# Attention over a masked context: mask placement on VectorE, the maximum blocks moved up by one, and the order of rows in the key and query transfers

**Trace summary.** The page is one execution under the profiler, slowest core; times in us unless marked ns, Lnnn a source line. Parts: engine busy times, 40 slices in busy tenths (PEclk is TensorE's granted clock), DMA queues, the critical chain, the costliest instruction groups (busy, mean ns, idle before and its releaser), DMA issues.

```text
span 2373.9 us, 42511 instructions
## 1 busy us (share of the span) xinstructions
PE 2039.5 (86%) x14068; PEld 1278.1 (54%) x14132; DVE 1502.1 (63%) x2303; ACT 1308.7 (55%) x2338; POOL 1115.9 (47%) x970
## 2 busy tenths in 40 slices
PE   5699998699996135899999999999999999998889
PEld 2444444444443123556666556665666655666766
DVE  3377774377766996566676676666667666663622
ACT  2276675276773241466676666665667666663411
POOL 3155564246565481065564564654556456464000
PEclk8899999899998556999999999999999999997759
DMA  7511135411102251000000000200000000002000
GB/s 246 164 57 54 54 95 168 135 55 53 56 16 81 99 185 42 36 8 7 7 7 7 0 7 7 77 8 1 7 7 7 1 5 7 7 0 88 1 0 9
DMA packets 53389, 110.99 MB, mean 47 GB/s; under 512 B 5916, under 2 KB 37935, under 8 KB 47535
## 3 DMA queue, kind: packets, MB, share of 16 engines
q1 hardware_dynamic: 53298, 109.80, 14.3%
HBM read 87.50 MB, written 22.28 MB: 46 GB/s over the span
## 4 chain that ended last, share of the span: by engine, by line
PE 66%; DVE 15%; ACT 8%; issue 6%; DMA 4%; POOL 1%; SPq 0%; ACTq 0%; DVEq 0%; POOLq 0%
PE proj_bank L1232 21%; PE score_bank L1314 9%; PE score_bank L1300 8%; PE score_bank L1083 4%; PE proj_bank L1123 4%; ACT RS L898 3%; PE turn_bank L1108 3%; ACT RS L935 3%; DVE RS L1556 2%; DMA RS<-maskT_dram 2%; PE score_bank L1330 1%; PE turn_bank L1105 1%; DVE RS L329 1%; PE score_bank L1342 1%; DVE QR L1563 1%
## 5 line engine op out<-in xcount | busy, mean ns | idle before, releaser
L721 POOL TENSOR_TENSOR RV<-RV,RS 128x512 f32<-128x512 f32 x480 | 612.7, 1276 | 60.2 <-ACT RS L898 23.0
L1556 DVE CUSTOM_DVE_ANT_0 RS<-score_bank,RS 128x1024 bf16<-128x1024 f32 x256 | 303.7, 1222 | 127.4 <-PE score_bank L1083 124.3
L1772 DVE TENSOR_TENSOR RK<-score_bank,RK 128x512 f32<-128x512 f32 (+1 forms) x400 | 263.8, 660 | 167.3 <-PE turn_bank L1300 81.0
L1795 DVE TENSOR_TENSOR RS<-RS,turn_bank 128x1024 f32<-128x1024 f32 (+1 forms) x288 | 311.6, 1156 | 85.7 <-PE turn_bank L1246 85.7
L935 ACT ACTIVATE RS<-score_bank 128x512 f32<-128x512 f32 (+1 forms) x432 | 247.4, 577 | 158.0 <-DVE RK L1772 123.7
L1300 PE MATMUL score_bank<-QR,RK 64*128 64x256 f32 x1632 | 291.5, 398 | 41.2 <-ACT RS L935 40.7
L721 POOL TENSOR_TENSOR RV<-RS 128x512 f32<-128x512 f32 x32 | 41.1, 1283 | 552.1 <-ACT RS L898 552.1
L898 ACT ACTIVATE RS<-RS 128x1024 f32<-128x1024 f32 (+1 forms) x288 | 288.9, 1010 | 3.1 <-DVE RS L1795 2.6
L1314 PE MATMUL score_bank<-RS,RV 128*64 128x256 f32 x2176 | 271.9, 389 | 2.5 <-ACT RS L898 2.5
L1300 PEld LDWEIGHTS score_bank<-QR,RK 64*128 64x128 f32 x1632 | 188.6, 186 | 134.2 <-ACT RS L935 89.5
L1232 PE MATMUL proj_bank<-RK,RX 128*128 128x128 f32 x2048 | 238.4, 276 | 0.0
(11 more groups left out here) (271 smaller groups left out, 3307.7 us busy)
## 6 DMA issues: line engine op xcount, KB each, us to landing
key_parts<-RK SPq DMA_DIRECT2D x32, 384.0 KB, 2.7
RS<-key_parts SPq DMA_DIRECT2D x32, 384.0 KB
RX<-ctxT_dram SPq DMA_DIRECT2D x8, 1024.0 KB, 16.9
RS<-mask_dram SPq DMA_DIRECT2D x8, 1024.0 KB, 8.0
RS<-maskT_dram SPq DMA_DIRECT2D x8, 1024.0 KB, 13.4
RS<-key_parts SPq DMA_DIRECT2D x32, 256.0 KB
RX<-ctx_dram SPq DMA_DIRECT2D x16, 512.0 KB, 4.0
context_normed<-RX SPq DMA_DIRECT2D x16, 512.0 KB, 2.7
```

The source lines that it names most:

```text
L721: pool.tensor_tensor(acc[:, u, :], bank_c(u, 0) if n == 1 else acc[:, u, :], bank_c(u, n), ALU.add)\
L1556: dve.tensor_tensor_reduce(unread[:, i % 2, :], [WIDE0, WIDE1][i % 2][:, :], maskb[:, t, c * 1024:(c + 1) * 1024], 1.0, NEG, ALU.add, ALU. ...
L1772: ins = dve.tensor_tensor(run_max[:, 0:w], bank, run_max[:, 0:w], ALU.max)
L1795: dve.tensor_tensor(x, x, TP[0][:, S:2 * S].unsqueeze(1).broadcast_to(list(x.shape)), ALU.add)\
```

**Timings so far.**

| What | Before |
|---|---|
| profiled execution | 2375.76 us, span 2373.9 us |
| TensorE matmul busy | 2039.5 us (86%) |
| VectorE busy | 1502.1 us (63%) |
| ScalarE busy | 1308.7 us (55%) |
| one head of the second batch, first maximum block to first maximum block (640.62 to 656.04 us) | 15.42 us |
| first exponent product of a batch | 120.99 us in the first batch |
| chain that ended last | TensorE 66%, VectorE 15%, ScalarE 8%, issue 6%, DMA 4% |

**Computes.**

```python
x = x + xattn(layernorm(x), ctx, ctx, mask, Wq, bq, Wk, bk, Wv, bv, Wo, bo)
# inside xattn, for each batch and head:
scores = einsum('bhqd,bhkd->bhqk', q, k) / sqrt(d_k)
scores = where(mask == 0, -1e9, scores)
p = softmax(scores, axis=-1)
out = einsum('bhqk,bhkd->bhqd', p, v)      # then the output projection
...
```

**Change tried.** VectorE copies the mask of steps 6 and 10 of head h into the score bank, after maximum blocks 3 and 6 (counted from 0) of head h + 1; TensorE's mask products of these steps go and it waits for the copies. Block 0 of head h + 2 is issued at the end of head h, ahead of the turn of head h + 1, and the other seven blocks stand one step earlier. In the preparation the mask pieces are asked for one stage earlier, and in the first batch also converted one stage earlier; the first head's maximum blocks start after value tile 7, where it was 8. In `head_in` the row index p becomes the outer one and the part index g the inner one, for keys and queries alike, so that a row lands in another partition of the same 48, 32 or 16; the bytes stay the same.

```diff
-PIECES_AFTER = ((), (2, 3), (4,), (5,))
-PIECES_AT = ((), (0, 1), (2,), (3,))
+FIRST_MAX_AT = 7
+PIECES_ASKED = (((2, 3), (4,), (5,), (6,)), ((), (2, 3), (4,), (5,)))
+PIECES_AT = (((0, 1), (2,), (3,), (4,)), ((), (0, 1), (2,), (3,)))
-MAX_AT = {0: (0,), 2: (1,), 3: (2,), 5: (3,), 6: (4,), 8: (5,), 9: (6,), 11: (7,)}
+MAX_AT = {1: (1,), 2: (2,), 4: (3,), 5: (4,), 7: (5,), 8: (6,), 10: (7,)}
+PLACED_BY_DVE = (6, 10)
+PLACED_AFTER_MAX = {3: 6, 6: 10}
...
                 for i in range(NPK // 4):
+                    for n in PIECES_ASKED[b][i]:
+                        mask_piece(n)
                     for e in range(4):
...
-                    for n in PIECES_AFTER[i]:
-                        mask_piece(n)
...
-                                     .rearrange("a m g p k -> (a m g) p k")).then_inc(ks_in[u], 16)
+                                     .rearrange("a m g p k -> p (a m g) k")).then_inc(ks_in[u], 16)
...
-                                     .rearrange("m g p k -> (m g) p k").broadcast_to([hi, 16, S])).then_inc(ks_in[u], 16)
+                                     .rearrange("m g p k -> p (m g) k").broadcast_to([16, hi, S])).then_inc(ks_in[u], 16)
...
                     if n in PLACED_BY_ACT:
                         pe.wait_ge(a_placed, g * len(PLACED_BY_ACT) + PLACED_BY_ACT.index(n) + 1)
+                    elif n in PLACED_BY_DVE:
+                        pe.wait_ge(a_placed_dve, g * len(PLACED_BY_DVE) + PLACED_BY_DVE.index(n) + 1)
...
                         if n == EXP_STEPS - 1 and not last:
+                            if not last_but_one:
+                                maximum_scores(h + 2, (u + 2) % KEY_SLOTS, 0)
                             turn_maxima(h + 1)
...
+                def mask_placed(h, n):
+                    dve.wait_ge(a_exp, (b * H + h) * EXP_STEPS + bank_left_at(n) + 1 + EXP_AHEAD)
+                    dve.tensor_copy(EB[EXP_BANK[n]], maskT[:, 2 * n:2 * n + 2, :].rearrange("p k q -> p (k q)"))\
+                        .then_inc(a_placed_dve, 1)
...
+                        if placing and i in PLACED_AFTER_MAX:
+                            mask_placed(h - 1, PLACED_AFTER_MAX[i])
...
-                with dve.Fori(0, H) as h:
+                maxima(0, placing=False)
+                with dve.Fori(1, H) as h:
                     maxima(h)
+                for n in PLACED_BY_DVE:
+                    mask_placed(H - 1, n)
```

More of the change, by code:

```diff
@@ L177, in program @@
         a_turned, a_rows = sem("a_maxima_turned"), sem("a_maxima_in_queries")
-        a_placed = sem("a_mask_placed")
+        a_placed, a_placed_dve = sem("a_mask_placed"), sem("a_mask_placed_dve")
         a_scored, a_exp, a_weighed, a_out = sem("a_scored"), sem("a_exp"), sem("a_weighed"), sem("a_out")
@@ L492, in head_in @@
                                      key_parts[bass.ds(b, 1), bass.ds(half, 1), lo:hi, bass.ds(row, 16), :]
-                                     .rearrange("a m g p k -> (a m g) p k")).then_inc(ks_in[u], 16)
+                                     .rearrange("a m g p k -> p (a m g) k")).then_inc(ks_in[u], 16)
                         sp.dma_start(qryS[p0:p1, u, :],
                                      qry_parts[bass.ds(half, 1), n:n + 1, bass.ds(row, 16), bass.ds(b * S, S)]
-                                     .rearrange("m g p k -> (m g) p k").broadcast_to([hi, 16, S])).then_inc(ks_in[u], 16)
+                                     .rearrange("m g p k -> p (m g) k").broadcast_to([16, hi, S])).then_inc(ks_in[u], 16)
                 head_in(0, 0)
-                for i in (6, 7):
-                    mask_piece(i)
+                for n in range(sum(PIECES_ASKED[b], (0, 1))[-1] + 1, 8):
+                    mask_piece(n)
                 for h in range(1, KEY_SLOTS):
@@ L1126, in weigh, with head @@
                     mm.then_inc(a_weighed, 1)
-                def head(h, u, first=False, last=False):
+                def head(h, u, first=False, last=False, last_but_one=False):
                     for n in range(EXP_STEPS):
@@ L1143, in _ @@
                     values(n)
-                    if b and n == NPJ - MAX_STEPS:
+                    if b and n == FIRST_MAX_AT:
                         pe.wait_ge(pa_x, QT * b)
-                    if n >= NPJ - MAX_STEPS:
-                        maximum_scores(0, 0, n - (NPJ - MAX_STEPS))
+                    if FIRST_MAX_AT <= n < FIRST_MAX_AT + MAX_STEPS:
+                        maximum_scores(0, 0, n - FIRST_MAX_AT)
+                pe.wait_ge(keys_one, 17)
+                maximum_scores(1, 1, 0)
+                turn_maxima(0)
                 pe.wait_ge(pja_out, b * NPJ + RING + NPJ)
-                pe.wait_ge(keys_one, 17)
-                turn_maxima(0)
                 for h in range(KEY_SLOTS):
@@ L1156, in _ @@
                 for h in range(H - KEY_SLOTS, H):
-                    head(h, h % KEY_SLOTS, last=(h == H - 1))
+                    head(h, h % KEY_SLOTS, last=(h == H - 1), last_but_one=(h == H - 2))
                 weigh(H - 1, 1, 3)
@@ L1533, in _ @@
                 for i in range(NPK // 4):
-                    for n in PIECES_AT[i]:
+                    for n in PIECES_AT[b][i]:
                         mask_taken(b, n)
@@ L1544, in _ @@
                             .then_inc(kp_r, 1)
-                for n in range(4, 8):
+                for n in range(PIECES_AT[b][-1][-1] + 1, 8):
                     mask_taken(b, n)
@@ L1548, in _, with maxima @@
                 dve.sem_inc(waited, 1)
-                def maxima(h):
+                def mask_placed(h, n):
+                    dve.wait_ge(a_exp, (b * H + h) * EXP_STEPS + bank_left_at(n) + 1 + EXP_AHEAD)
+                    dve.tensor_copy(EB[EXP_BANK[n]], maskT[:, 2 * n:2 * n + 2, :].rearrange("p k q -> p (k q)"))\
+                        .then_inc(a_placed_dve, 1)
+                def maxima(h, placing=True):
                     g = b * H + h
```

**Outcome.** Run time went up by 0.83%.

The changed kernel took 2395.88 us, the median of 4 runs (2392.44 to 2397.05), against 2375.45 us before (2373.96 to 2377.87). The ratio is 1.0083 with a 95% interval of 1.0065 to 1.0100: slower by 20 us.

What follows compares the result with a forecast made beforehand. The prediction took TensorE, working in order, to set the pace in the head loop, 15.42 us a head. It summed 2376 + 60 (loop) - 40 (preparation) = 2396 us, between 2366 and 2418, with chance 0.72 of slower.

Steps and rivals of the forecast that it cites:

- a head loop that loses: Head loop: waits for VectorE's copies outweigh the savings, net about +2 us a head, 30 heads: +60 us.
- a preparation that gives back: Preparation of both batches: new row order and mask pieces asked earlier save some 20 us a batch: -40 us.
- 1.3 and 1.7 us: Steps 6 and 10 of a head: TensorE stands still about this long, the copy ending about 2.6 us after its block starts.
- 0.9 us a head: Head loop: saving from two dropped mask products, about 0.22 us each, and the ended 0.50 us wait for the maxima.
- few DMA engines carrying the transfers of heads: Preparation: few of 16 DMA engines carry heads' transfers, mostly 55 to 110 GB/s; rows with p outermost should spread over more.
- mask pieces that were asked for late: Preparation: VectorE waits 9.40 us for a mask piece; pieces asked earlier should land in time.
- The strongest way to faster: Steps 6 and 10: shorter copy and wake-up, loop loses only 30 us, preparation gives 40 us and more: 2362 us; faster 0.2.

**Why the prediction was right.**

The prediction was 2396 us, as 2376 + 60 - 40: a head loop that loses and a preparation that gives back. Both terms held, each by itself. The heads of both batches take 58.3 us longer in the trace, and the new loop on the old preparation alone took 57.9 us more than the kernel before. The way to the heads is 37.4 us shorter in the trace, and the new preparation with the old loop alone gained 41.5 us.

**The main cause of the slowdown is that TensorE stands still in steps 6 and 10 of a head until VectorE has copied the mask**, 1.22 and 1.65 us by the profile's brackets, 1.38 and 1.81 us counted from where TensorE was free. The prediction had 1.3 and 1.7 us, from the 0.79 us after which VectorE takes up a block, its 1.22 us for the block and 0.69 us for a copy, less what TensorE has to do in between. The copy measured 0.69 us, though the row it was taken from copies the other way, out of PSUM. That it is the waiting and not the work was shown by moving the same 64 copies one or two blocks forward in VectorE's order: 2322.97 us in place of 2395.88 us. Moving only the one for step 6 took off 34.8 us. With no copies at all the kernel took 2311.17 us, so the copies cost 84.7 us.

**The gains in the loop.** The prediction gave 0.9 us a head for the two mask products (0.22 us each) and for the end of the wait of 0.50 us for the maxima. In the trace those waits, 9.9 and 9.6 us in the two batches, are gone; in many heads they had been longer than 0.50 us, up to 0.9 us. The copies undo all of it and more, so this term cannot be read from the changed kernel; without copies, the order of the blocks gives 22.6 us over the kernel with only the new preparation. Bringing block 0 forward is 18.5 us of that.

**What was luck.** That the loop came out within 3 us of 60 us is in part two misses that cancel. The prediction's own numbers for the copies, 1.3 and 1.7 us of standing still less 0.44 us for the products, are 77 us over 30 heads, and for the maxima 15 us; measured were 84.7 us (2395.88 - 2311.17) and 22.6 us. And for the 40 us of the preparation it gave causes but no sum.

**The preparation.** The prediction laid the 40 us to two causes: few DMA engines carrying the transfers of heads, and mask pieces that were asked for late. Alone, the new order of rows gave 21.2 us and the earlier pieces 14.6 us; together they gave 33.1 us. The rest, some 7 to 8 us, it had not named: the first head's maxima start one tile of the projected values sooner, so that TensorE has a tile to compute while VectorE ends them; its wait there falls from 3.47 to 0.85 us, and its granted clock stays at 1.00 (2.4 GHz) where it was 0.50 (1.2 GHz) from 104 to 107 us, behind the longer wait. That the pieces would land in time held for the one it named, whose wait fell from 9.40 to 1.39 us, but not for the last ones: the longest wait for a piece, 18.82 us before, is still 12.41 us. On the first cause the prediction said only that few engines carry the transfers, from the low rate in the trace; with the part index outermost mostly 1 to 2 tenths of the 16 engines were busy while they were outstanding, and 2 or 3 packets under way at a time, with the row index outermost mostly 8 to 9 tenths, and 15 packets or more. By the Trainium skill (DMA: Bandwidth & Descriptors, "Why a DMA increments its semaphore by 16 and not by 1") the number of engines is the largest up to 16 that divides the slowest dimension above size 1 of both access patterns. An estimate by that rule is 3 engines for a dimension of 3 parts, 2 for one of 2 parts and 16 for one of 16 rows; the busy shares and the packets of this case agree with it.

**The strongest way to faster** that the prediction named, a copy or wake-up shorter than estimated, did not come: the copy took 0.69 us in all 64 cases, and the products of step 6 started 0.74 us after the copy did (658.21 to 658.95 us).

The fastest version is the changed one without copies: 2311.17 us, 0.9722 of the kernel before. It keeps every other part of the change. With one copy left, for step 6 and behind an earlier block, the time was the same, 2311.68 us.

**What to carry to other kernels.**

Before work is moved to an engine with idle time, count what the engine that will wait has left to do between the event that starts the moved work and its use of it; here 0.9 to 1.3 us of TensorE's work stood against a chain of 2.7 us through VectorE (656.27 to 658.95 us), and that VectorE was busy for only 63% of the span did not help. Place such a copy behind an event that lies a whole chain ahead, and ask even then whether it pays, since the queue it joins has followers: two products of 0.22 us were not worth two copies of 0.69 us. In a transfer, put the dimension that many DMA engines can share outermost, and read the busy share of the DMA engines beside the rate: here one to two tenths, with transfers outstanding, went with 2 or 3 packets under way, and the order of rows alone gave 21.2 us.

**What the runs showed of the hardware that was not expected.**

Some short VectorE instructions are stretched by a GpSimd instruction that runs beside them. In the kernel before, the last steps of a head's maxima on 128x2 elements (VectorE and GpSimd, in order of time):

```profile
652.07 1.26 POOL L648 TENSOR_TENSOR RK<-RK 128x512 f32<-128x512 f32 x1 [0.18 <-POOL RK L660]
...
652.40 0.16 DVE L1560 TENSOR_REDUCE nm<-mpart 128x2 f32<-128x8 f32 x1
...
652.59 0.77 DVE L1563 CAST QR<-nm 128x2 bf16<-128x2 f32 x1
...
653.51 0.72 POOL L648 TENSOR_TENSOR RK<-RK 128x256 f32<-128x256 f32 x1 [0.18 <-POOL RK L648]
653.59 0.67 DVE L1567 CAST QR<-nm 128x2 bf16<-128x2 f32 x1
654.29 0.17 DVE L1569 TENSOR_TENSOR QR<-nm,QR 128x2 bf16<-128x2 f32 x1
```

The cast on L1563 takes 0.17 us at its shortest in this trace; here it takes 0.77 us and ends at 653.36, as the GpSimd instruction ends at 653.33; the next one takes 0.67 us and ends at 654.26, beside 654.23. The reduction at 652.40, beside the same GpSimd instruction, is not stretched. In this trace 29 of the 32 casts on L1563 and 27 of the 32 on L1567 last longer than 0.3 us, and each of these ends 0.025 to 0.031 us behind a GpSimd instruction. The Trainium skill (SBUF — State Buffer, "Who interferes with whom") says that VectorE in a two-port mode and GpSimd hold their shared port pair in turn, the later one blocked until the earlier one ends; these ends agree with it.

This bears on the wait for the maxima. In the head shown the two casts are 1.10 us longer than at their shortest, and TensorE then waits 0.50 us for their result, so by an estimate from these rows that wait would be gone without the stretching. In the changed kernel the 64 casts take 12.5 us in the place of 46.5 us, which is why VectorE's busy time rises by only 12 us although the copies add 44.2 us. In the kernel without copies, where no head but one in a batch waits for its maxima, they still take 26.3 us. No run here moved the GpSimd work away, so what the stretching costs the kernel was not measured.

With the row index outermost, the busy share of the DMA engines rose from mostly 1 to 2 tenths to 8 to 9 tenths, but their rate only from 55 to 110 GB/s, mostly, to 140 to 210 GB/s. So a busy DMA engine moved less than before: a packet of 8 KB took 0.31 us in the median from 95 to 113 us of the kernel before, and 0.74 us from 84 to 94 us of the kernel after. What limits it there was not tried.
